# A token mixer with gated recurrence and top-2 experts: earlier padding rows, two tile loads moved, one wait lowered, and matrix products without a reader in the first rounds

### Which function is being tuned?

```python
def reference(x, cls_tok, ...):
    # 16 images, 256 tokens of width 512 each, from complex exponentials
    h = 2.0 * einsum('chn,hnl->chl', Ct, exp(dA_log * l)).real
    h = concatenate([broadcast(cls_tok), h], axis=1)              # 257 tokens
    # gated recurrence over the tokens
    xn = layernorm(h)
    delta, b_proj, c_proj = split(layernorm(xn, gamma, beta) @ W_in + b_in)
    h_t = (1 - sigmoid(delta)) * h_t + sigmoid(delta) * b_proj    # scan over tokens
    h = h + (h_t * tanh(c_proj)) @ W_out + b_out + xn @ W_skip + b_skip
    # experts: 8 of hidden width 352, the best 2 per token, and a shared one of 704
    y = layernorm(h)
    w, idx = top_k(softmax(y @ gate_w), 2)
    routed = sum_e comb[e] * ((silu(y @ w_gate[e]) * (y @ w_up[e])) @ w_down[e])
    shared = (silu(y @ sw_gate) * (y @ sw_up)) @ sw_down
    return h + routed + shared
```

### What does the change do?

1. `shared_down(i)` waits for both tiles of the group before, no longer for VectorE's reading of tile 0 of its own group before tile 1 starts (the two tiles have banks of their own).
2. The padding rows go through a helper: four experts where all eight stood, two behind the transposes of that round, two on the ScalarE queue. `room()`, which gives their places, stands in the middle of the round.
3. In round 16 the choice and the places come earlier among the shared expert's products (after three of four); in round 17 the choice stands first, and the two parts of the table between the products.
4. SyncE issues four tile loads ahead of the first transposes of hidden values, where there were eight; the others follow one per tile.
5. TensorE runs 36, 10 and 28 products without a reader in rounds -1 and 0, and in round 0 the input projection of group 1 stands ahead of the features of group 2.

```diff
@@ -772,6 +772,15 @@
         turns = lambda i, b: (i - b % 4) * 4 + 16
         xcount = lambda i, b: (i - b) * (32 // UNROLL) + 32
 
+        def pad_rows(eng, e):
+
+            turn = eng.value_load(roti[0:1, e:e + 1], min_val=0, max_val=P - 1)
+            row = eng.value_load(runi[0:1, e:e + 1], min_val=0, max_val=ZERO - 3 * P)
+            eng.dma_start(xs_d[bass.ds(row, 3 * P), 2 * D:XW].bitcast(I32),
+                          pads_d[e].rearrange("r q w -> (r q) w")[bass.ds(turn, 3 * P)]).then_inc(c_z, 16)
+            eng.dma_start(xs_d[bass.ds(row, 3 * P), 0:2 * D].bitcast(I32).rearrange("(i p) w -> p i w", p=P),
+                          zrow[:, 0:2 * D].bitcast(I32).rearrange("p (o w) -> p o w", o=1).broadcast_to([P, 3, D])).then_inc(c_z, 16)
+
         with nc.Block() as block:
 
             @block.sync
...
                     if isinstance(k, int) and k == NCH:
-
-
                         sp.wait_ge(c_ri, 1)
                         sp.wait_ge(c_pw, 64)
...
+                        for e in range(4):
+                            pad_rows(sp, e)
                     if isinstance(k, int) and k == LAST:
 
 
                         sp.wait_ge(c_wo, 32 * NCH)
                         sp.wait_ge(c_sca, 64 * (NCH + 1))
                         sp.wait_ge(d_tb, 1)
-                        for b in range(2):
+                        for b in range(4):
                             load(b, b)
                     if has(k + 1):
...
                             apart(sp, c_sps)
                             sp.dma_start_transpose(x3T[:, i].rearrange("p h k t -> p (h k) t"),
                                                    x3w[:, i, 0:2 * D]).then_inc(c_e3[i], 16)
+                    if isinstance(k, int) and k == NCH:
+                        for e in range(4, 6):
+                            pad_rows(sp, e)
...
                 iterate(sp, body)
-                for b in range(2, UNROLL):
-                    load(b, b)
...
                     sp.dma_start_transpose(gT2[b % 4][:].rearrange("p h k t -> p (h k) t"),
                                            gh[b % 2][:].rearrange("p h n -> p (h n)")).then_inc(d_tr[b % 4], 16)
-                    if not at_end(i + AHEAD) and not (isinstance(i, int) and i < 4):
-                        sp.wait_ge(d_ys[b % 2], halfcount(i - 4, b))
-                        apart(sp, d_sps)
+                    if not at_end(i + AHEAD):
+                        if not (isinstance(i, int) and i < 4):
+                            sp.wait_ge(d_ys[b % 2], halfcount(i - 4, b))
+                            apart(sp, d_sps)
                         load(i + AHEAD, (b + AHEAD) % UNROLL)
...
                     def shared_down(i):
                         n = k - 1
-                        at_least(pe, c_dev, n * 2 + i)
+                        at_least(pe, c_dev, n * 2)
...
+                    def idle_products(count):
+
+                        for i in range(count):
+                            MM(BD[0][:], ident16[:], wskip[:, 0, 0, :], start=True, stop=True)
+
                     if isinstance(k, int) and k == -1:
+                        idle_products(36)
                         features(k)
+                    if isinstance(k, int) and k == 0:
+                        idle_products(10)
                     if has(k - 1):
-                        for m in range(4):
+                        early = 1 if isinstance(k, int) and k == LAST else 3 if isinstance(k, int) and k == NCH else 4
+                        for m in range(early):
                             gate_up_shared(m)
                         ranks()
+                        for m in range(early, 4):
+                            gate_up_shared(m)
                     if has(k):
                         project(0)
                     if has(k - 1):
@@ -1089,9 +1103,7 @@
                     if has(k - 1):
                         for i in range(tiles(k - 1)):
                             shared_down(i)
-                    if htok(k + 2) and not (isinstance(k, int) and k == -1):
-                        features(k)
-                    if has(k + 1):
+                    def input_project():
                         n, w, nt = k + 1, cols(k + 1), tiles(k + 1)
                         for i in range(nt):
...
                             last = split3(dst.rearrange("p (i t) -> p i t", t=P), lambda s_, a: win[:, s_, a, m * S:(m + 1) * S],
                                           lambda s_, b: x2T[:, 0:nt, b, s_, :], range(KD))
                         last.then_inc(c_gt, 1)
+
+                    first_win = isinstance(k, int) and k == 0
+                    if first_win:
+                        idle_products(28)
+                        input_project()
+                    if htok(k + 2) and not (isinstance(k, int) and k == -1):
+                        features(k)
+                    if has(k + 1) and not first_win:
+                        input_project()
...
+                    if isinstance(k, int) and k == NCH:
+                        act.wait_ge(c_ri, 1)
+                        act.wait_ge(c_pw, 64)
+                        pad_rows(act, 6)
                     if has(k):
                         rows_hi(k, 0, q)
+                    if isinstance(k, int) and k == NCH:
+                        pad_rows(act, 7)
...
+                    def gate_tanh():
+                        n, w = k + 1, cols(k + 1)
+                        act.wait_ge(c_gt, n + 1)
+                        at_least(act, c_yf, n)
+                        A(th[:, 0:w], BG[:, 0:w], ACT.Tanh, bias=cbh[:, 0:1], scale=0.5 * SXW)
+                        A(tc[:, 0:w], BG[:, TOK:TOK + w], ACT.Tanh, bias=cb[:, 2:3], scale=SXW).then_inc(c_th, 1)
+
+                    first_win = isinstance(k, int) and k == 0
+                    if first_win:
+                        gate_tanh()
...
                         tok_out(k + 2, 1)
-                    if has(k + 1):
-                        n, w = k + 1, cols(k + 1)
-                        act.wait_ge(c_gt, n + 1)
-                        at_least(act, c_yf, n)
-                        A(th[:, 0:w], BG[:, 0:w], ACT.Tanh, bias=cbh[:, 0:1], scale=0.5 * SXW)
-                        A(tc[:, 0:w], BG[:, TOK:TOK + w], ACT.Tanh, bias=cb[:, 2:3], scale=SXW).then_inc(c_th, 1)
+                    if has(k + 1) and not first_win:
+                        gate_tanh()
...
+                def room():
+
+                    link(TT(used[:, 0, :], run[:], ecap[:], ALU.add))
+                    link(TT(cmp1[:, :, 0:TILES - 1], used[:, 0, :].rearrange("p (e o) -> p e o", o=1).broadcast_to([P, E, TILES - 1]),
+                            jf[:, 1:TILES].rearrange("p (o j) -> p o j", o=1).broadcast_to([P, E, TILES - 1]), ALU.is_ge))
+                    link(RED(used[:, 1, :], cmp1[:, :, 0:TILES - 1], AX.X, ALU.add))
+                    link(STT(roti[:], used[:, 1, :], -float(P), used[:, 0, :], ALU.mult, ALU.add))
+                    nc.vector.tensor_copy(runi[:], run[:]).then_inc(c_ri, 1)
+
...
                     shared, tokens2 = has(k - 1), htok(k + 2) and not (isinstance(k, int) and k == -1)
+                    if isinstance(k, int) and k == LAST:
+                        choose(k - 1)
                     if shared:
                         gprod(k - 1, 0)
                     if has(k):
                         w = cols(k)
                         v.wait_ge(c_yh, k + 1)
                         TT(yT[:, 1, 0:w], hsc[:, 0:w], yT[:, 0, 0:w], ALU.subtract).then_inc(c_yl, 1)
+                    at_last, before_last = (isinstance(k, int) and k == j for j in (LAST, NCH))
                     if shared:
+                        if before_last:
+                            choose(k - 1)
                         gprod(k - 1, 1)
-                        choose(k - 1)
+                        if at_last:
+                            place(k - 1)
+                        elif not before_last:
+                            choose(k - 1)
                         glow(k - 1, 0)
+                        if at_last:
+                            table(0)
                         gprod(k - 1, 2)
+                        if before_last:
+                            place(k - 1)
+                            room()
                     elif tokens2:
...
                         gprod(k - 1, 3)
-                        place(k - 1)
+                        if at_last:
+                            table(1)
+                        elif not before_last:
+                            place(k - 1)
                         if tokens2:
...
-                    if isinstance(k, int) and k == LAST:
-                        table(0)
...
-                    if isinstance(k, int) and k == LAST:
-                        table(1)
...
```

### What did one profiled run look like?

The page is one execution under the profiler, slowest core; times in us unless marked ns, Lnnn a source line. Parts: engine busy times, 40 slices in busy tenths (PEclk is TensorE's granted clock), DMA queues, the critical chain, the costliest instruction groups (busy, mean ns, idle before and its releaser), DMA issues.

```text
span 1255.4 us, 26490 instructions
## 1 busy us (share of the span) xinstructions
PE 1066.7 (85%) x7869; PEld 700.4 (56%) x7870; DVE 813.4 (65%) x2123; ACT 347.8 (28%) x658; POOL 383.5 (31%) x352
## 2 busy tenths in 40 slices
PE   2056798999999999999999994759899999999995
PEld 2035566657666776567665761525455555555552
DVE  7965877888888878888788663324344444444443
ACT  5312332343344333433344321101111111111110
POOL 1010220222122211221122210115455555555554
PEclk8556798999999999999999998889999999999998
DMA  7323245444544545354534589458998788778885
GB/s 249 99 44 94 68 139 133 125 143 160 155 123 134 170 137 167 98 166 151 169 102 148 164 260 351 141 109 177 191 226 137 129 136 131 128 128 134 131 131 71
DMA packets 311150, 183.57 MB, mean 146 GB/s; under 512 B 261218, under 2 KB 280034, under 8 KB 309044
## 3 DMA queue, kind: packets, MB, share of 16 engines
q1 hardware_dynamic: 294548, 137.45, 44.4%
q0 software_dynamic: 15504, 36.46, 14.4%
q10 hardware_dynamic: 1040, 8.91, 1.7%
HBM read 53.40 MB, written 79.73 MB: 106 GB/s over the span
## 4 chain that ended last, share of the span: by engine, by line
PE 60%; DVE 15%; SPq 6%; issue 4%; DMA 3%; POOLq 0%; ACT 0%; DVEq 0%; POOL 0%
PE bank L994 22%; PE bank L1144 9%; PE bank L1134 9%; PE bank L1135 9%; PE bank L1069 5%; PE bank L1008 4%; DVE wexp L1327 3%; SPq L799 2%; DVE h L1507 2%; DVE wexp L1343 2%; DVE stat L1510 1%; DVE h L1508 1%; DVE x2w L1558 1%; DMA mixed<-mixed 1%; DVE h L1520 1%
## 5 line engine op out<-in xcount | busy, mean ns | idle before, releaser
L994 PE MATMUL bank<-wexp 128*128 128x256 f16 (+2 forms) x3252 | 409.2, 287 | 7.0 <-DVE yT L1528 4.1
L994 PEld LDWEIGHTS bank<-wexp 128*128 128x128 f16 x3252 | 310.6, 99 | 86.3 <-issue 12.1
L1134 PE MATMUL bank<-wexp,rows_in 128*128 x852 | 256.4, 314 | 10.8 <-issue 3.6
L1135 PE MATMUL bank<-wexp,rows_in 128*128 x852 | 255.9, 313 | 0.0
L1069 PE MATMUL bank<-wexp 128*128 128x512 f16 x495 | 126.6, 414 | 40.5 <-DVE h L1520 40.5
L924 POOL TENSOR_TENSOR inv<-var,power 128x4 f32<-128x4 f32 x17 | 29.2, 1716 | 409.9 <-DVE var L1500 409.9
L972 POOL DMA_INDIRECT out<-x2w,rows_in x71 | 113.4, 1597 | 120.5 <-DMA out<-x2w,rows_in 83.7
L960 POOL TENSOR_TENSOR ex<-base,ld 128x8 f32<-128x8 f32 x71 | 120.1, 1692 | 84.6 <-DVE ld L1630 68.4
L1651 DVE SCALAR_TENSOR_TENSOR mixed<-bank,mixed 128x352 f32<-128x352 f32 x71 | 37.2, 525 | 165.3 <-ACT mixed L1284 115.2
L1008 PE MATMUL bank<-wexp 64*128 64x64 f32 x1024 | 72.0, 299 | 65.3 <-DVE wexp L1332 65.3
L1134 PEld LDWEIGHTS bank<-wexp,rows_in 128*128 128x128 f16 x852 | 83.3, 98 | 68.5 <-issue 28.3
(11 more groups left out here) (281 smaller groups left out, 1245.8 us busy)
## 6 DMA issues: line engine op xcount, KB each, us to landing
w_halves<-rows_in SPq DMA_DIRECT2D x16, 704.0 KB, 4.9
wexp<-w_halves ACTq DMA_DIRECT2D x1, 8704.0 KB
wexp<-w_halves SPq DMA_DIRECT2D x8, 1088.0 KB
h_tok<-tokens SPq DMA_DIRECT2D x16, 512.0 KB, 3.1
mixed<-h_tok SPq DMA_DIRECT2D x32, 256.0 KB
out<-h SPq DMA_DIRECT2D x32, 256.0 KB
w_halves<-rows_in SPq DMA_DIRECT2D x16, 384.0 KB, 5.0
x_slots<-zrow SPq DMA_DIRECT2D x8, 768.0 KB, 4.8
```

Of the source, the lines that this page charges most:

```text
L994: last = MM(dst, stat_of(step, a), mov_of(step, b), start=(s_ == 0 and a + b == 0), stop=(s_ == len(steps) - 1 and a == 1))
L1134: MM(GB[:, 0:H], xT[b][:, a, c, :], wexp[:, u, o:o + H], start=s_, stop=e_)
L1135: last = MM(UB[:, 0:H], xT[b][:, a, c, :], wexp[:, u, o + H:o + 2 * H], start=s_, stop=e_)
```

### How long did it take before?

| | |
|---|---|
| median of three runs | 1255.14 us |
| profiled execution | 1257.11 us, span 1255.4 us |
| TensorE busy | 1066.7 us (85%) |
| VectorE busy | 813.4 us (65%) |
| ScalarE busy | 347.8 us (28%) |
| GpSimd busy | 383.5 us (31%) |
| TensorE's mean granted clock | 0.931 of full |

### Faster or slower?

Change in run time: -3.9%.

The changed kernel took 1209.62 us (median of four runs, 1202.73 to 1211.92) against 1256.23 us of the kernel before (median of four): by the comparison of the runs 0.9614 of it, with an interval from 0.9556 to 0.9673. It is 46.6 us faster. The time lies inside the range of the prediction, 9.6 us above its single figure.

A forecast was written before the change was run, and what follows sets the result against it. TensorE was taken to stand on the path in all four places the change acts. The terms 17 + 5 + 8 + 23 + 6 = 59 us gave 1196 us, raised for meeting transfers to 1200, between 1180 and 1222.

The forecast's parts named there:

- the lowered wait: Shared expert's second down product, sixteen rounds: of TensorE's 40.5 us, 23 us saved; in the first rounds the next wait takes some.
- 17 of the 19.9 us: Passage to the experts: half the padding writes, begun some 14 us earlier, end before the rows are ready, saving 17 us.
- this meeting: Transfers that now meet, above all ScalarE's padding behind the large weight load, lose some gain: 1200 us instead of 1196.
- Eight loads or four: Expert tiles: four loads ahead of the first hidden-value transposes save 8 of the 11.8 us that TensorE waits for them.
- Products without a reader: First rounds: they fill part of TensorE's 65.3 us wait for VectorE and raise the clock; products behind take some 6 us less.
- The earlier choice, places and table of the last round: Last round, ahead of the expert tiles: tile loads start earlier, giving about 5 us more.

### Why was the prediction right in its direction and range, and which steps missed?

**The main cause.** The largest part of the 46.6 us is the lowered wait of the shared expert's second down product. The kernel before had TensorE stand 40.5 us in sixteen rounds until VectorE had read the first tile of the group's two, although both tiles have banks of their own. With that one wait put back into the changed kernel it took 1230.24 us instead of 1209.62, 20.6 us more, and TensorE's wait there was 37.8 us again. The prediction took 23 us for it. It was right that part of the freed time goes to the next wait: TensorE's wait for VectorE at the features is 19.7 us in the changed kernel and 7.1 us with the wait put back. In the last round of this stage the time saved is lost for another reason: TensorE gets sooner to rows that aren't there yet, and stands 18.5 us for them instead of the 15.2 with the wait put back.

**The step that missed: 17 of the 19.9 us that TensorE waits for the last group's rows.** The prediction took half the padding ahead of the transposes, begun some 14 us sooner, to be over before the rows are ready. The wait stayed at 18.5 us. The padding did begin 12.0 us sooner, counted from a landmark of the same round, the start of GpSimd's power for the last group. But there it met the 8.7 MB load of expert weights, which the ScalarE queue issues at the end of the round before: four experts' padding took SyncE from 717.99 us until the transposes at 746.43 us, as long as eight had (757.56 to 786.58 us), with two writes of 6.04 and 7.49 us. The rows of the second tile had been made at 742.88 us. With that load issued only behind the transposes the same four experts' padding flowed at 3.6 us each and the wait fell to 3.5 us. Without any of SyncE's padding ahead of the transposes, and the load in its old place, it was 9.7 us. So load and padding together hold the rows up: without the one or the other the wait is shorter. The load delays also the making of the rows: counted from that landmark VectorE was done with the second tile after 54.6 us with the load moved, and after 58.9 us in the changed kernel and also without padding ahead of the transposes. The prediction named this meeting as a reason to go above its sum, and gave it only 4 us.

**What that step was worth.** Moving the padding gave 7.8 us, not 17: with the padding as before and all else changed the kernel took 1217.4 us, and TensorE waited 26.0 us. The wait of 18.5 us looks unmoved since two changes act on it: the rows come 7.7 us sooner after that landmark, and TensorE itself is sooner there. And the rest of the wait isn't simply to be had: with the load behind the transposes, and with the padding behind them, the first tile's rows came late instead, with waits of 17.9 and 11.1 us and times of 1220.1 and 1217.07 us.

**Eight loads or four.** The prediction took 8 us for four tile loads ahead of the first transposes of hidden values, where there were eight. It was right that TensorE's 11.8 us of waiting for transposed hidden values came from eight loads ahead of them on one queue: the wait is gone in the changed kernel and 11.4 us with eight loads put back. That kernel took 1219.78 us, 10.2 us more by the medians, but that size is less sure than the cause: the expert stage took 420.8 to 430.2 us in kernels with the same code there, and the trace of the kernel with eight loads lost some 4 us already in the first rounds, which the loads don't touch.

**The first rounds.** Products without a reader were taken to give 6 us through the clock. Without them the kernel took 1213.32 us, 3.7 us more, with intervals that overlap; in the traces GpSimd's power for the second group, a landmark behind these rounds, came 7.1 us later. The direction is borne out by the duration of the features' first 64 products, 7.09 us without them and 3.79 us with them, at a granted clock of 0.50 and 1.00. What the step left out is the order: with the input projection ahead of the features and no such product that landmark came 3.5 us sooner than in the kernel before. It also left out that the raised clock may be lost again: in four of six traces with the products it was in part, as in one where TensorE stood 2.58 us behind them and these 64 products took 5.79 us.

**The last round and the table.** The earlier choice, places and table of the last round were taken to give 5 us. From the router's second product on the last rows to the first expert product it is 24.3 us instead of 29.3, which looks like the 5 us that were forecast. No run isolates them; but by the traces 1.7 us of them are the lowered wait's, which counts above, and the step itself is left with the 3.1 us that TensorE no longer waits for the first tile's rows.

**The sum.** By the medians of the runs that undo one part each, the parts are 20.6 for the wait, 7.8 for the padding, 10.2 for the loads and 3.7 for the products; with the 3.1 us of the last round, from the traces, that makes 45 us, beside the 46.6 measured. That they add up so well is luck in part: the medians were taken in three sessions, and the interval of the changed kernel's ratio is 7 us to either side. And in the traces of four of the kernels, those with eight loads, with the padding as before and the two others that move padding or load, 3.8 to 4.3 us are lost in the first rounds, where their edits change nothing; whether their medians hold that loss too, no run shows. Of the forecast 59 us the padding was 9 us too high; the other terms missed by some 2 us each, to either side. The forecast gain was 55 us after 4 had been taken off for meeting transfers, and the range of some 20 us to either side took in the rest of the miss.

### What carries over to other kernels?

A wait that guards a buffer should name the last reader of that buffer alone; one count too high cost this kernel some 20 us over sixteen rounds, and the profile shows such a wait as an engine that is otherwise full and stops for the same releaser once a round. A transfer moved earlier is to be priced at the traffic of its new place: here half as many writes took as long, as they met an 8.7 MB load. When a wait on the path is removed, look at what its gain runs into next, and measure a moved transfer by a landmark of its own round rather than by the length of the wait behind it.

### What did the runs show of the hardware that had not been expected?

A DMA's issue can itself be slow. Beside the weight load a padding write held SyncE's queue for 7.49 us, and with the load moved behind the transposes the two stores of rows behind it held the queue for 15.27 us. Where the load came only later, SyncE's eight padding writes ahead of the transposes took 0.41 to 1.14 us each; the two stores took 1.96 us in the changed kernel. The median time to landing of SyncE's padding writes in the passage rose from 4.8 to 9.8 us, in these rows of the DMA issues from 700 to 850 us, before and after (out<-in, queue, count, KB each, us to landing):

```profile
x_slots<-zrow SPq DMA_DIRECT2D x8, 768.0 KB, 4.8
```

```profile
x_slots<-zrow SPq DMA_DIRECT2D x6, 768.0 KB, 9.8
...
x_slots<-zrow ACTq DMA_DIRECT2D x2, 768.0 KB, 13.7
```

The load and most of the padding stand on queues of different engines, and the padding is slower beside the load all the same. The Trainium skill, "DMA: Bandwidth & Descriptors", section "Queues, rings and completion order", says that each DMA engine takes turns between the queues that have work for it, packet by packet; the 9.8 instead of 4.8 us on SyncE's queue beside ScalarE's load fit that, though no run here shows the order of the packets.

The gain of the products without a reader went with the gap between them and the real work: with gaps of 1.45 and 1.59 us behind them the features' first 64 products took 3.79 us, with 2.11 and 2.15 us 4.92 and 5.00 us, with 2.56 and 2.58 us 5.74 and 5.79 us, and without them 7.09 us. No run set the gap by itself, so this is what the six traces have together and not a cause that was tested.
